# One change of tile shape in the batch's wrapped piece, scores ahead of the experts' products, later masks in 64x64 tiles

## The chip, the core and the metric

The kernel runs on one core of a Trainium2 chip. The metric is the device time of one execution in microseconds. TensorE (PE) does matmuls and transposes, VectorE (DVE), ScalarE (ACT) and GpSimd (POOL) work on tiles in SBUF and PSUM, SyncE (SP) issues DMA transfers. The engines run programs of their own and meet by semaphores.

## The reference, cut to what matters

The input is x of 4 batches x 512 tokens x 128 features. Two layers follow, each `x + s * silu(moe)`, where s comes from attention and moe from eight experts, both on the layer's normalised input:

```
# layer 0: 16 heads of 8, causal window of 64 back
masked   = (q k^T / sqrt(8)) * mask
fitness  = 1 / (denom * sum_t 1/denom),  denom = mean_s sigmoid(masked) + 0.5
attn     = softmax(masked * fitness + (1 - mask) * -1e10)
s        = (attn v) w_o + b_o
moe      = 2 * expert[max(top2)](xn)          # one expert per token, gelu
# layer 1: 16 heads of 8, overlapping windows of 64 tokens, one each 32 tokens
for each window: wo = softmax(q k^T * scale) v, blended linearly with the window before
s        = mlp(layernorm(ctx wproj + bproj + x)) + ...
moe      = expert[argmax(gates)](xn)           # relu
```

## The kernel before

**Layout.** The tokens of each batch are rolled by 16 places, so that layer 1's windows begin at multiples of 32; the last window of a batch thereby lies partly at its end and partly at its start. NU = 8 pieces of 64 tokens make a batch, B = 4. A piece of layer 1 holds two windows (w = 0, 1) for 16 heads as 8 pairs (pr) x 2 (par). A matmul's tile is the part of PE's array that it uses: 64x64 means 64 rows and 64 columns, so four such products can be placed on the array.

**The pipeline.** The program is written out by hand as periods p = 1 to 10 of 11 steps, s = at(p, k) = 11 p + k. In period p, layer 0's scores of batch p-1 run in steps 0 to 7 (one piece a step), and the logits of batch p-2 in steps 3 to 10 (u = k - 3); layer 1 does the same four periods later (scores of batch p-5, logits of p-6), and its MLP two after that. Each engine's program loops over p and k and calls the pieces of a step in one fixed order; this order is what the change edits. An instruction that waits holds up all that is behind it on its engine.

**A piece.** Layer 0's scores (`scores0`, masks at L613 for the first 128 queries and L615 for the others, products at L623) go into one of two slots of PSUM (SLOT, 1024 columns each). ACT takes their tanh (L950), DVE reduces the slot (gm, L1225), which frees it, and then the tanh's tile (tsum, L1228). `logits0` (L654 masks, L661 to L664 products) fills a slot, ACT's exp (L959) frees it, and PE weighs the values (`weigh0`, L679). Layer 1 has `scores1` (masks of the edges L743, products L749), freed by DVE's `reduce1` (L1329), and `logits1` (L769, L775), freed by the exp. The slots turn over all these units in a fixed order. The piece m = 7 of a batch in layer 1 holds the window that is wrapped: the products of its w = 1 are two, one of 32 rows at the batch's start and one of 32 at its end, in 64x32 tiles, where all others have 64x64. So a wrapped unit has 8 x (2 + 4) = 48 products, an ordinary one 32, and a wrapped one exists for the scores and the logits of each batch, eight in all.

**The experts.** Tokens are sorted by expert and go through twelve groups of two tiles for each layer (the last of one). A group takes three steps: in step s, PE turns the gathered rows (`pe_turn`, L377), ACT copies them (`act_turn`), PE multiplies them up (`pe_up`, L387); in s+1, DVE adds the bias (L422 in layer 0, L426 in layer 1), ACT takes the gelu (L413, layer 0 alone); in s+2, PE multiplies down (`pe_down`, L399), DVE adds its bias into ys (`vec_out`, L434), SP stores ys, and POOL loads the weights of the group after next (`load_weights`, L364, which waits for ys). Layer 0's groups start in steps (1,4), (1,6), (1,8), (1,10), (2,1), (2,3), (2,5), (2,7), (2,9), (3,0), (3,2), (3,4), layer 1's in every second step from (7,2) to (9,2).

**Other names.** `spread_rms` (L595) spreads the norms of q and k; `fold_biases` (L695 to L698) multiplies layer 1's layernorm biases into its weights, `keep_folded` on DVE (L1306 to L1311) copies the result, and `out_bias` (L704) uses it. `pick8b` (L1099) belongs to the routing of layer 1, which PE's count of routes (L541) waits for; moe (L1155) to the one-hots of its routes.

Of the kernel before, what the change touches and what calls it, by code (L numbers as in the profile page):

```python
# [12 lines left out]
P = 128  # L13
# [85 lines left out]
def block_kernel(nc, a, out, dbg):  # L99
    with ExitStack() as ctx:  # L100
# [403 lines left out]
        def parts64(m, w):  # L504

            lo = 64 * m + 32 * w
            return ((0, lo, 64),) if lo + 64 <= T else ((0, 0, 32), (32, lo, 32))

        def span128(row, u):

            if u > 0:
                return row[:, 64 * u - 64:64 * u + 64]
            return row.rearrange("p (a k) -> p a k", k=64)[:, 0:NU:NU - 1, :]

        def tensor_program(te):
# [82 lines left out]
            def scores0(b, n):  # L598
                t, hf = n // 2, n % 2
                place = PLACE["p1", 0, b, n]  # L600
                if n == 0:
                    te.wait_ge(f.qld, 96 * (b + 1))
                    te.wait_ge(*k_packed0(b))
                    if b < 2:
                        te.wait_ge(spare_in[b], 64)
                    if b == 0:
                        te.wait_ge(in_["masks"], 16)
                slots[place].take(te, f.mx, NU * b + n + 1)
                bank = [SLOT[place][:, 512 * par:512 * par + 512] for par in range(2)]
                for par in range(2):  # L610
                    r = slice(64 * par, 64 * par + 64)
                    if t == 0:
                        te.matmul(bank[par], identb, maskq[:, 0, :], start=True, stop=False, skip_group_check=True)  # L613
                    else:
                        te.matmul(bank[par], eyeb[r, :], maskq[r, 1, :], start=True, stop=False, skip_group_check=True)  # L615
                for blk in range(2):
                    q0 = t * P + 64 * blk
                    for j in range(4):
                        for par in range(2):
                            r = slice(64 * par, 64 * par + 64)  # L620
                            o = bank[par][64 * blk:64 * blk + 64, j * P:(j + 1) * P]
                            w_, k = Q0[b][r, 4 * hf + j, q0:q0 + 64], K0[b]
                            ins = te.matmul(o, w_, span128(k[r, 4 * hf + j, :], q0 // 64), start=False, stop=True, skip_group_check=True)  # L623
                ins.then_inc(f.sc1, 1)
# [102 lines left out]
            def scores1(b, m):  # L727
# [12 lines left out]
                if masked:  # L740
                    for par in range(2):
                        r = slice(64 * par, 64 * par + 2)
                        te.matmul(bank[par], shl[r, 0, :], edge[r, m // (NU - 1), :], start=True, stop=False, skip_group_check=True)  # L743
                for pr in range(8):
                    for w in range(2):
                        for par in range(2):
                            r = slice(64 * par, 64 * par + 64)
                            for to, lo, n in parts64(m, w):
                                ins = te.matmul(bank[par][64 * w + to:64 * w + to + n, 64 * pr:64 * pr + 64], q[r, pr, lo:lo + n],  # L749
                                                span64(k[r, pr, :], m, w), start=not masked, stop=True, skip_group_check=True)  # L750
                ins.then_inc(g1.sc1, 1)

            def turn_max(b):
# [4 lines left out]
            def logits1(b, m):  # L758
                place = PLACE["p2", 1, b, m]
                if m == 0:  # L760
                    te.wait_ge(g1.shld, 32 * (b + 1))
                    if b == 0:
                        te.wait_ge(g1.row, 32)
                slots[place].take(te, g1.p, NU * b + m + 1)
                bank = [SLOT[place][:, 512 * par:512 * par + 512] for par in range(2)]
                q, k = Q1[b], K1[b]
                for par in range(2):
                    r = slice(64 * par, 64 * par + 7)
                    te.matmul(bank[par], shl[r, {0: 1, NU - 1: 2}.get(m, 0), :], shp[r, m, :], start=True, stop=False, skip_group_check=True)  # L769
                for pr in range(8):  # L770
                    for w in range(2):
                        for par in range(2):
                            r = slice(64 * par, 64 * par + 64)
                            for to, lo, n in parts64(m, w):
                                ins = te.matmul(bank[par][64 * w + to:64 * w + to + n, 64 * pr:64 * pr + 64], k[r, pr, lo:lo + n],  # L775
                                                span64(q[r, pr, :], m, w), start=False, stop=True, skip_group_check=True)
                ins.then_inc(g1.sc2, 1)

            def weigh1(b, m):
# [62 lines left out]
            for p in PERIODS:  # L842
                b0, b1, c = p - 1, p - 5, p - 7
                for k in range(STEPS):
# [16 lines left out]
                        turn_fitness(b0)  # L861
                    if 0 <= b1 < B and k == 8:
                        turn_max(b1)
                    if s in GROUP:
                        ex.pe_turn(te, GROUP[s], edb)
                    if s - 2 in GROUP:
                        ex.pe_down(te, GROUP[s - 2], exb)
                    if 0 <= b0 < B and k < NU:
                        scores0(b0, k)
                    if 0 <= b1 < B and k < NU:  # L870
                        scores1(b1, k)
                    if 1 <= b0 + 1 < B:
                        if k < 2:
                            project0(b0 + 1, k)
# [18 lines left out]
                        sum_tokens(0)  # L893
                    if s == ROUTE_AT + 4:
                        sum_tokens(1)
                    if s == at(1, 6):
                        fold_biases()
                    if s == at(1, 7):
                        out_bias()
                    if 0 <= b1 < B and k in (2, 4):  # L900
                        values1(b1, k // 2 - 1)
                    if 0 <= b0 < B and k == 8:
# [11 lines left out]
                        weigh0(b0 - 1, u - 1)  # L914
                    if 0 <= b1 - 1 < B and u >= 1:
                        weigh1(b1 - 1, u - 1)
                    if k == STEPS - 1:
                        if 0 <= b0 - 1 < B:
                            weigh0(b0 - 1, NU - 1)
                        if 0 <= b1 - 1 < B:  # L920
                            weigh1(b1 - 1, NU - 1)

        def scalar_program(ac):
# [85 lines left out]
            for p in PERIODS:  # L1009
                b0, b1, c = p - 1, p - 5, p - 7  # L1010
                for k in range(STEPS):
# [2 lines left out]
                        exp(f, 0, b0 - 1, u)  # L1014
                    if 0 <= b1 - 1 < B and u >= 0:
                        exp(g1, 1, b1 - 1, u)
                    if s in GROUP:
                        ex.act_turn(ac, GROUP[s])
                    if 0 <= b0 < B and k < NU:
                        tanh(b0, k)  # L1020
                    if 1 <= b0 + 1 < B:
                        if k < 2:
                            keep_in0(b0 + 1, k)
# [27 lines left out]
        def vector_program(dv):  # L1051
# [366 lines left out]
            for p in PERIODS:  # L1418
                b0, b1, c = p - 1, p - 5, p - 7
                for k in range(STEPS):  # L1420
# [33 lines left out]
                    if 0 <= b1 - 2 < B and k < 2:  # L1454
                        for n in ((1,), (2, 3))[k]:
                            keep_out1(b1 - 2, n)
                    if s - 2 in GROUP:
                        ex.vec_out(dv, GROUP[s - 2])
                    if 0 <= b0 < B:
                        if k == 8:  # L1460
                            fitness(b0)
# [11 lines left out]
                        reduce0(b0, k)  # L1473
                    if 0 <= b1 < B and k < NU:
                        reduce1(b1, k)
                    if 0 <= b0 < B and k == 7:
                        inverse(b0)
                    for n in range(B):
# [13 lines left out]
                        one_hots()  # L1492
                    if s == ROUTE_AT + 4:
                        keep_tokens(1)
                    if s == at(1, 7):
                        keep_folded()
                        keep_out_bias()
                    if 0 <= c < B:
                        if k == 2:
# [371 lines left out]
```

## Time and profile before

| | before |
|---|---|
| time, median of 3 runs (lowest, highest) | 586.77 us (583.97, 587.67) |
| profiled execution, span | 579.27 us, 577.6 us |
| mean granted clock of PE | 0.790 |
| PE busy | 426.6 us (74%), 6346 instructions |
| PE weight loads | 302.9 us (52%) |
| DVE busy | 392.1 us (68%), 934 instructions |
| ACT busy | 209.8 us (36%) |
| POOL busy | 139.0 us (24%) |

The busy shares are means over stages of different kinds. The span runs from the first to the last instruction of the profiled execution. The granted clock is 1 at 2.4 GHz and 0.5 at 1.2 GHz. The chain of work is followed back from the last instruction, at each step to what released it; in it, "issue" is time in which an engine waited for nothing that the profile shows. In rows of the timeline, a pair of brackets at the end holds the engine's idle time ahead of the row and what ended it.

### The profile page before, as it was taken

To read this page: it belongs to the slowest core of one execution; us is meant where nothing else is said; L and a number is where in the kernel's file an instruction comes from. 1 tells how busy PE (TensorE), PEld (TensorE's weight loads), DVE (VectorE), ACT (ScalarE), POOL (GpSimd) and SP (SyncE) were. 2 spreads that over 40 slices of the span, in tenths; PEclk is the share of its full clock that TensorE was granted. 3 is DMA by queue.
4 is the path that set the end of the run, shared out by engine and by line. 5 is a ranking of instruction groups with operands and counts; after the bars stand their busy time and mean duration, and the time that the engine had idled before them with its cause. 6 is when DMAs were issued, how large, how long until landed. Compare 5 with 4: busy or idle time off the path is not lost.

```text
span 577.6 us, 15083 instructions
## 1 busy us (share of the span) xinstructions
PE 426.6 (74%) x6346; PEld 302.9 (52%) x6350; DVE 392.1 (68%) x934; ACT 209.8 (36%) x247; POOL 139.0 (24%) x161
## 2 busy tenths in 40 slices
PE   3568666786878576756679579588998778978736
PEld 1436565655657343424345256365686656875424
DVE  6778964887556978798774868883548445463256
ACT  2334413756347524341332332035410352108113
POOL 4204035322210020404232020213222522112622
PEclk9865979997887957665776775588798888989758
DMA  8863197555451052141621400543335434230102
GB/s 248 250 176 109 35 244 206 189 141 150 125 158 55 6 128 59 37 110 32 166 71 30 110 22 26 176 116 105 102 102 154 163 104 102 79 94 15 45 10 86
DMA packets 46935, 62.61 MB, mean 108 GB/s; under 512 B 9266, under 2 KB 38578, under 8 KB 46610
## 3 DMA queue, kind: packets, MB, share of 16 engines
q1 hardware_dynamic: 38612, 33.26, 20.9%
q0 software_dynamic: 8256, 28.40, 16.6%
q8 instruction: 50, 0.82, 0.6%
q14 instruction: 17, 0.14, 0.1%
HBM read 39.15 MB, written 6.55 MB: 79 GB/s over the span
## 4 chain that ended last, share of the span: by engine, by line
PE 47%; DVE 31%; issue 9%; ACT 8%; another core or an unknown queue 3%; POOL 1%; DMA 1%; SPq 0%; ACTq 0%; DVEq 0%
PE ps_turn L399 9%; PE ps_turn L387 5%; DVE tsum L1228 4%; DVE gm L1225 4%; PE ps_score L749 3%; PE ps_proj L679 3%; PE ps_score L810 3%; PE ps_proj L821 3%; PE ps_proj L792 3%; PE ps_score L775 2%; PE ps_proj L688 2%; DVE turned L1278 2%; ACT pT L959 2%; DVE left L314 2%
## 5 line engine op out<-in xcount | busy, mean ns | idle before, releaser
L959 ACT ACTIVATE pT<-ps_score 128x1024 f32<-128x1024 f32 x64 | 65.4, 1023 | 148.0 <-PE ps_score L775 68.9
L399 PE MATMUL ps_turn<-wblock,xn 128*128 128x128 f32 x368 | 56.2, 317 | 10.0 <-ACT xn L413 9.2
L356 POOL DMA_INDIRECT xg<-rows,token_of x46 | 45.8, 997 | 62.0 <-DVE token_of L1161 45.2
L364 POOL DMA_DIRECT2D wblock<-in_L_we x38 | 21.8, 575 | 160.4 <-issue 160.4
L399 PEld LDWEIGHTS ps_turn<-wblock,xn 128*128 128x128 f32 x368 | 53.3, 230 | 11.9 <-ACT xn L413 10.7
L950 ACT ACTIVATE pT<-ps_score 128x1024 f32<-128x1024 f32 x32 | 32.7, 1022 | 72.8 <-PE ps_score L623 70.2
L1329 DVE TENSOR_REDUCE gm<-ps_score 128x16 f32<-128x1024 f32 x32 | 39.0, 1218 | 23.9 <-PE ps_score L749 20.9
L1225 DVE TENSOR_REDUCE gm<-ps_score 128x8 f32<-128x1024 f32 x32 | 39.0, 1219 | 19.6 <-ACT pT L950 15.0
L387 PE MATMUL ps_turn<-xgT,wblock 128*128 128x128 f32 x368 | 48.9, 288 | 3.9 <-issue 3.9
L387 PEld LDWEIGHTS ps_turn<-xgT,wblock 128*128 128x128 f32 x368 | 45.6, 201 | 6.1 <-issue 5.7
L1535 POOL DMA_INDIRECT moe<-sorted_y,pos x32 | 31.7, 990 | 49.1 <-DMA sorted_y<-ys 29.4
L434 DVE TENSOR_TENSOR ys<-ps_turn,wblock 128x256 f32<-128x256 f32 (+1 forms) x24 | 9.9, 412 | 45.5 <-PE ps_turn L399 45.4
L1228 DVE TENSOR_REDUCE tsum<-pT 128x8 f32<-128x1024 f32 x32 | 38.7, 1208 | 0.0
L1278 DVE STREAM_TRANSPOSE turned<-ps_proj 128x512 f32<-128x512 f32 x32 | 22.7, 708 | 19.4 <-PE ps_proj L792 11.9
L679 PE MATMUL ps_proj<-pT,v 128*32 128x256 f32 x256 | 27.7, 514 | 6.1 <-DVE turned L1278 5.0
L792 PE MATMUL ps_proj<-pT,v 128*18 128x64 f32 x1024 | 27.6, 251 | 5.1 <-issue 3.0
L426 DVE TENSOR_SCALAR xn<-ps_turn,wblock 128x128 f32<-128x128 f32 x92 | 25.1, 342 | 5.2 <-PE ps_turn L387 4.5
L792 PEld LDWEIGHTS ps_proj<-pT,v 128*18 128x18 f32 x1024 | 19.5, 113 | 15.3 <-issue 11.6
L1515 POOL TENSOR_TENSOR rstd<-var,neghalf 128x8 f32<-128x8 f32 x4 | 6.7, 1675 | 75.4 <-DVE var L1070 75.4
L810 PE MATMUL ps_score<-sqk,third 128*128 128x512 f32 x32 | 20.4, 779 | 4.3 <-ACT pT L959 3.0
L654 PE MATMUL ps_score<-masks 64*128 64x512 bf16 x64 | 17.0, 479 | 5.0 <-ACT pT L959 2.8
L959 ACT ACT_TABLE_LOAD x14 | 18.0, 1283 | 4.7 <-remote 2.5
(280 smaller groups left out, 860.9 us busy)
## 6 DMA issues: line engine op xcount, KB each, us to landing
wblock<-in_L_we POOLq DMA_DIRECT2D x38, 578.0 KB
wblock<-in_L_we SPq DMA_DIRECT2D x8, 578.0 KB, 4.5
qT<-xs SPq DMA_DIRECT2D x24, 128.0 KB, 2.5
q2raw<-xn SPq DMA_DIRECT2D x24, 128.0 KB
sorted_y<-ys SPq DMA_DIRECT2D x22, 128.0 KB, 2.4
eq<-xs SPq DMA_DIRECT2D x18, 128.0 KB, 2.4
ek<-xl SPq DMA_DIRECT2D x18, 128.0 KB
rows<-xn SPq DMA_DIRECT2D x8, 256.0 KB
```

The source lines that it names most:

```text
L356: po.indirect_dma_start(out=xg[:, 2 * (g % 2) + n, :], out_offset=None, in_=rows[g // NG], in_offset=bass.IndirectOffsetOnAxis(ap=token_of ...
L387: ins = te.matmul(bank[:, c * P:(c + 1) * P], w1[:, 2 * (g % 2) + n, c * P:(c + 1) * P], xgT[:, n, :], start=True, stop=True)
L399: ins = te.matmul(EX[:, n * P:(n + 1) * P], hT[:, n, c * P:(c + 1) * P], w2[:, 2 * (g % 2) + n, c * D:(c + 1) * D], start=(c == 0), stop=( ...
L679: ins = te.matmul(o, v0[b % 2][:, u, 32 * g:32 * g + 32], pT[:, n % 2, par * 512 + hf * 256:par * 512 + hf * 256 + 256], start=True, stop= ...
L792: ins = te.matmul(o, v[:, b % 2, m, 18 * h:18 * h + 18], pT[:, n % 2, 64 * h:64 * h + 64], start=True, stop=True)
L810: te.matmul(SLOT[place][:, n * T:(n + 1) * T], W["L1_mw1"][:, ch * P:(ch + 1) * P], hxT[:, :], start=True, stop=True).then_inc(m1.up, 1)
L950: nc.scalar.activation(th[:, n % 2, :], SLOT[PLACE["p1", 0, b, n]], ACT.Tanh, scale=0.5).then_inc(f.th, 1)
L959: nc.scalar.activation(pT[:, n % 2, :], SLOT[PLACE["p2", L, b, u]], ACT.Exp).then_inc(s.p, 1)
L1225: nc.vector.tensor_reduce(gmx[b % 2][:, t, :].rearrange("p (a r) -> p a r", a=2)[:, :, 4 * hf:4 * hf + 4], SLOT[PLACE["p1", 0, b, n]].rear ...
L1228: nc.vector.tensor_reduce(tsum[:, t, :].rearrange("p (a r) -> p a r", a=2)[:, :, 4 * hf:4 * hf + 4], th[:, n % 2, :].rearrange("p (a j k) ...
L1278: nc.vector.transpose(turned[:, :], CT).then_inc(s.tb, 1)
L1329: nc.vector.tensor_reduce(gm[:, b % 2, :].rearrange("p (a m r) -> p a m r", a=2, m=NU)[:, :, m, :], SLOT[PLACE["p1", 1, b, m]].rearrange(" ...
```

## The change

1. A new function `by_shape(m)` gives the order of the products within a piece of layer 1. For the wrapped piece, w is the outer loop and pr the inner; for the others nothing changes.
2. On PE, `scores0` and `scores1` are called ahead of `pe_turn` and `pe_down`. On ACT, `tanh` is called ahead of `act_turn`. On DVE, `vec_out` is called behind the reduces and the pieces around them.
3. The masks of layer 0's scores, behind the first 128 queries, are written by four matmuls in 64x64 tiles in place of two in 64x128, and the loops over j and blk are exchanged.
4. `fold_biases` is called in (1,5) and not (1,6), `keep_folded` in (1,6) and not (1,7); `out_bias` stays in (1,7) but moves behind `pe_up` and `weigh0`.

```diff
+        def by_shape(m):
+            if m == NU - 1:
+                return [(pr, w) for w in range(2) for pr in range(8)]
+            return [(pr, w) for pr in range(8) for w in range(2)]
...  scores0
-                        te.matmul(bank[par], eyeb[r, :], maskq[r, 1, :], start=True, stop=False, skip_group_check=True)
-                for blk in range(2):
-                    q0 = t * P + 64 * blk
-                    for j in range(4):
+                        for blk in range(2):
+                            te.matmul(bank[par][64 * blk:64 * blk + 64, :], eyeb[r, 64 * blk:64 * blk + 64], maskq[r, 1, :],
+                                      start=True, stop=False, skip_group_check=True)
+                for j in range(4):
+                    for blk in range(2):
+                        q0 = t * P + 64 * blk
...  scores1, and logits1 alike
-                for pr in range(8):
-                    for w in range(2):
-                        for par in range(2):
+                for pr, w in by_shape(m):
+                    for par in range(2):
...  PE's program
+                    if 0 <= b0 < B and k < NU:
+                        scores0(b0, k)
+                    if 0 <= b1 < B and k < NU:
+                        scores1(b1, k)
                     if s in GROUP:
                         ex.pe_turn(te, GROUP[s], edb)
                     if s - 2 in GROUP:
                         ex.pe_down(te, GROUP[s - 2], exb)
-                    if 0 <= b0 < B and k < NU:
-                        scores0(b0, k)
-                    if 0 <= b1 < B and k < NU:
-                        scores1(b1, k)
...
-                    if s == at(1, 6):
+                    if s == at(1, 5):
                         fold_biases()
-                    if s == at(1, 7):
-                        out_bias()
...  behind weigh1
+                    if s == at(1, 7):
+                        out_bias()
...  ACT's program
+                    if 0 <= b0 < B and k < NU:
+                        tanh(b0, k)
                     if s in GROUP:
                         ex.act_turn(ac, GROUP[s])
-                    if 0 <= b0 < B and k < NU:
-                        tanh(b0, k)
...  DVE's program
-                    if s - 2 in GROUP:
-                        ex.vec_out(dv, GROUP[s - 2])
...
                         reduce1(b1, k)
+                    if s - 2 in GROUP:
+                        ex.vec_out(dv, GROUP[s - 2])
...
+                    if s == at(1, 6):
+                        keep_folded()
                     if s == at(1, 7):
-                        keep_folded()
                         keep_out_bias()
```

On PE, in period 7 at the end of batch 2's scores of layer 1, the wrapped piece begins with two masks of the edges (L743, in the changed kernel L751). Names in brackets are semaphores waited for. Before:

```order
L743 MATMUL ps_score<-edges 128x512 [waits m_hidden]
L743 MATMUL ps_score<-edges 128x512
L749 MATMUL ps_score<-kT,xnT 64x64 x2
L749 MATMUL ps_score<-kT,xnT 32x64 x4
L749 MATMUL ps_score<-kT,xnT 64x64 x2
L749 MATMUL ps_score<-kT,xnT 32x64 x4
```

There are eight such pairs of rows. With the change there is one:

```order
L751 MATMUL ps_score<-edges 128x512 [waits m_hidden]
L751 MATMUL ps_score<-edges 128x512
L756 MATMUL ps_score<-kT,xnT 64x64 x16
L756 MATMUL ps_score<-kT,xnT 32x64 x32
L798 MATMUL ps_proj<-pT,v 18x64 [waits a1_probs]
```

The same 48 products stand in two runs of one shape each, not in sixteen.

On PE, period 2, step 5: the logits of batch 0, an experts' group that is turned (L377) and another that is multiplied down (L399), the scores of batch 1, and the spread of the norms (L595). Before:

```order
L664 MATMUL ps_score<-q2raw,kT 128x64 x16
L377 MATMUL ps_turn<-first,xg 128x128 [waits x_biased,x_rows_in_ring0]
L377 MATMUL ps_turn<-first,xg 128x128
L399 MATMUL ps_turn<-wblock,xn 128x128 [waits x_biased,x_hidden]
L399 MATMUL ps_turn<-wblock,xn 128x128 x7
L615 MATMUL ps_score<-masks 128x512 [waits a0_max]
L615 MATMUL ps_score<-masks 128x512
L623 MATMUL ps_score<-ek,eq 64x128 x16
L595 MATMUL ps_proj<-rmsn,spread 128x128 [waits a0_q_normalised]
```

With the change:

```order
L672 MATMUL ps_score<-q2raw,kT 128x64 x16
L622 MATMUL ps_score<-masks 64x512 [waits a0_max]
L622 MATMUL ps_score<-masks 64x512 x3
L631 MATMUL ps_score<-ek,eq 64x128 x16
L377 MATMUL ps_turn<-first,xg 128x128 [waits x_biased,x_rows_in_ring0]
L377 MATMUL ps_turn<-first,xg 128x128
L399 MATMUL ps_turn<-wblock,xn 128x128 [waits x_biased,x_hidden]
L399 MATMUL ps_turn<-wblock,xn 128x128 x7
L601 MATMUL ps_proj<-rmsn,spread 128x128 [waits a0_q_normalised]
```

Masks and scores stand ahead of the experts' products, and the masks are four.

On DVE, the same step: the experts' output (ys), the two reduces of the scores, and the bias of the group that was multiplied up. Before:

```order
L434 TENSOR_TENSOR ys<-ps_turn,wblock 128x256 [waits x_stored_ring1,x_down]
L1225 TENSOR_REDUCE gm<-ps_score 128x2x4 [waits a0_tanh]
L1228 TENSOR_REDUCE tsum<-pT 128x2x4
L422 TENSOR_TENSOR xn<-ps_turn,wblock 128x512 [waits x_down,x_up]
L422 TENSOR_TENSOR xn<-ps_turn,wblock 128x512 [waits x_up]
```

With the change:

```order
L317 TENSOR_TENSOR xs<-left,xs 128x512 [waits a0_q_parts]
L1231 TENSOR_REDUCE gm<-ps_score 128x2x4 [waits a0_tanh]
L1234 TENSOR_REDUCE tsum<-pT 128x2x4
L434 TENSOR_TENSOR ys<-ps_turn,wblock 128x256 [waits x_stored_ring1,x_down]
L422 TENSOR_TENSOR xn<-ps_turn,wblock 128x512 [waits x_down,x_up]
L422 TENSOR_TENSOR xn<-ps_turn,wblock 128x512 [waits x_up]
```

The output ys stands behind the two reduces and still ahead of the bias.

## Rows read from the trace of the kernel before

**Rows 1.** The page's chain of work, share of the span by engine.

```profile
PE 47%; DVE 31%; issue 9%; ACT 8%; another core or an unknown queue 3%; POOL 1%; DMA 1%; SPq 0%; ACTq 0%; DVEq 0%
```

**Rows 2.** Chain in order of time, wrapped units: start us, us, what, instructions.

```profile
303.25 2.56 PE ps_score L749 x38
...
345.82 2.65 PE ps_score L749 x45
...
411.22 2.78 PE ps_score L749 x47
...
427.64 2.29 PE ps_score L775 x48
...
501.74 2.49 PE ps_score L775 x48
```

**Rows 3.** Timeline of PE, wrapped units: start us, us, line, names, tile, shapes.

```profile
306.31 0.60 PE L749 MATMUL ps_score<-ek,qT 64*32 64x64 bf16 x8 [0.50 <-issue]
...
357.07 2.98 PE L775 MATMUL ps_score<-qT,ek 64*64 64x64 bf16 x48
...
543.39 2.80 PE L775 MATMUL ps_score<-qT,ek 64*32 64x64 bf16 x46 [0.51 <-issue]
```

**Rows 4.** Timeline of PE, two ordinary units of layer 1.

```profile
374.35 0.64 PE L749 MATMUL ps_score<-kT,xnT 64*64 64x64 bf16 x32
...
385.50 0.45 PE L775 MATMUL ps_score<-eq,pT 64*64 64x64 bf16 x32
```

**Rows 5.** Stretches: from:to, length, engines' busy us, PE's clock, DMA share, GB/s.

```profile
374.30:375.00 0.70, 0.69 (x33) 0.51 (x32) 0.67 (x2) 0.00 (x0) 0.00 (x0) 0.50 0.00 0
385.40:386.00 0.60, 0.60 (x35) 0.46 (x34) 0.60 (x2) 0.00 (x0) 0.00 (x0) 1.00 0.10 33
303.20:306.90 3.70, 3.20 (x51) 2.04 (x49) 0.29 (x1) 1.02 (x1) 1.83 (x2) 0.50 0.24 58
...
411.20:414.00 2.80, 2.80 (x54) 1.85 (x56) 0.00 (x0) 1.81 (x2) 0.00 (x0) 0.56 0.19 67
```

**Rows 6.** Timeline of DVE and PE, behind two wrapped units.

```profile
347.24 0.29 DVE L1099 TENSOR_TENSOR pick8b<-second,pickA 128x128 f32<-128x128 f32 x1
...
362.98 0.80 PE L554 MATMUL ps_turn<-left,moe 128*128 128x46 bf16 x16 [2.93 <-DVE moe L1155]
```

**Rows 7.** Timeline of period 2, step 5: PE, ACT and DVE.

```profile
118.38 0.44 PE L377 MATMUL ps_turn<-first,xg 128*128 128x128 f32 x2
...
118.66 1.95 PE L399 MATMUL ps_turn<-wblock,xn 128*128 128x128 f32 x16
...
120.54 0.39 PE L615 MATMUL ps_score<-masks 64*128 64x512 bf16 x2
...
121.23 1.16 PE L595 MATMUL ps_proj<-rmsn,spread 128*128 128x128 f32 x8
...
121.38 1.02 ACT L950 ACTIVATE pT<-ps_score 128x1024 f32<-128x1024 f32 x1 [0.89 <-PE ps_score L623]
...
122.22 1.95 PE L387 MATMUL ps_turn<-xgT,wblock 128*128 128x128 f32 x16
...
122.43 1.23 DVE L1225 TENSOR_REDUCE gm<-ps_score 128x8 f32<-128x1024 f32 x1 [1.37 <-ACT pT L950]
...
124.70 1.28 DVE L422 TENSOR_TENSOR xn<-ps_turn,wblock 128x512 f32<-128x512 f32 x2
```

**Rows 8.** Waits, 95 to 190 us: who waits for whom, sum us, times, longest.

```profile
DVE ys L434 <- PE ps_turn L399: 17.6, 8, 3.9
...
PE ps_turn L399 <- ACT xn L413: 8.6, 5, 2.4
```

**Rows 9.** Timeline of PE, the output's bias of layer 1.

```profile
76.00 0.77 PE L704 MATMUL ps_proj<-third,fold 128*128 128x128 f32 x2 [5.50 <-DVE fold L1311]
```

**Rows 10.** Timeline, weights of an experts' group of layer 1 and their use.

```profile
446.14 0.56 POOL L364 DMA_DIRECT2D wblock<-in_L_we  x1 [0.58 <-issue]
...
451.97 3.28 PE L387 MATMUL ps_turn<-xgT,wblock 128*128 128x128 f32 x16 [1.75 <-issue]
```

More of the change, by code:

```diff
@@ L743, in scores1 @@
                         te.matmul(bank[par], shl[r, 0, :], edge[r, m // (NU - 1), :], start=True, stop=False, skip_group_check=True)
-                for pr in range(8):
-                    for w in range(2):
-                        for par in range(2):
[L747 to L750, printed above, removed]
+                for pr, w in by_shape(m):
+                    for par in range(2):
+                        r = slice(64 * par, 64 * par + 64)
+                        for to, lo, n in parts64(m, w):
+                            ins = te.matmul(bank[par][64 * w + to:64 * w + to + n, 64 * pr:64 * pr + 64], q[r, pr, lo:lo + n],
+                                            span64(k[r, pr, :], m, w), start=not masked, stop=True, skip_group_check=True)
                 ins.then_inc(g1.sc1, 1)
@@ L769, in logits1 @@
                     te.matmul(bank[par], shl[r, {0: 1, NU - 1: 2}.get(m, 0), :], shp[r, m, :], start=True, stop=False, skip_group_check=True)
[L770 to L776, printed above, removed]
+                for pr, w in by_shape(m):
+                    for par in range(2):
+                        r = slice(64 * par, 64 * par + 64)
+                        for to, lo, n in parts64(m, w):
+                            ins = te.matmul(bank[par][64 * w + to:64 * w + to + n, 64 * pr:64 * pr + 64], k[r, pr, lo:lo + n],
+                                            span64(q[r, pr, :], m, w), start=False, stop=True, skip_group_check=True)
                 ins.then_inc(g1.sc2, 1)
```

## The prediction

> **What bounds the kernel now.** I read the page's shares of the chain of work first [rows 1]: PE has 47% of it, DVE 31%, "issue" (an engine that stands still without waiting for anything the profile shows) 9%. So neither engine is the bound throughout. PE is where much small work lies close together, DVE where a step of layer 0 passes from scores to reduces to the bias. An edit that shortens PE's work counts only in the stretches where the chain runs over PE.
>
> Then I followed the chain in order of time and looked for the wrapped piece (the last of a batch's eight pieces of layer 1, scores at L749, logits at L775). There are eight such units, two for each batch. Six lie on the chain: one from 303.25 to the end of its last products at 306.91 (3.66 us, with a gap of 0.50 in it), one of 2.65 at 345.82, one of 2.78 at 411.22, and three of 2.29 to 2.49 between 427.64 and 501.74, of which the first and the last are shown [rows 2, 3]. The timeline shows the other two, 2.98 and 2.80 us [rows 3]. An ordinary unit of 32 products takes 0.45 us in a stretch with a granted clock of 1.00 (2.4 GHz) and 0.64 in one of 0.50 (1.2 GHz) [rows 4, 5]. A wrapped one has only 16 products more.
>
> Last I read one step of layer 0 in the timeline (period 2, step 5), and the waits of layer 0 between 95 and 190 us [rows 7, 8].
>
> **Part 1: the wrapped piece, one change of shape.** Before, every pair of heads goes through two products in 64x64 tiles and four in 64x32 tiles: 16 runs, 15 changes. 32 products of one shape cost 0.45, so 48 would cost 0.68. The 2.29 of [rows 2] leaves 1.61 for 15 changes, 0.11 us each. After, one change remains: 0.68 + 0.11 = 0.79, call it 0.8 at the full clock and 0.8 x 0.64/0.45 = 1.14 at half of it. The gain by unit:
> - 303, at a clock of 0.50 [rows 5]: 3.66 to 1.14 with the gap of 0.50 kept, so 2.0 is gained.
> - 345: 2.65, but only 0.9 counts. The next work on PE needs pick8b, which DVE ends at 347.24 + 0.29 = 347.53 [rows 6], while the unit now ends at 348.47.
> - 411, at a clock of 0.56 [rows 5]: 2.78 to 1.14, 1.6.
> - The three at full clock: 1.5, 1.5 and 1.7 (2.49 - 0.8): 4.7.
> - 357: nothing. It ends at 360.05; PE's next product waits until 362.98 for DVE's moe, 2.93 us [rows 6].
> - 543: not on the chain, between 0 and 2.0; I take 1.0, the middle.
>
> Sum 10.2. Less 2.0: the gap of 0.50 inside the unit at 303 has no releaser [rows 3]; it stands where PE is through its instructions fast, and the new unit is faster still. Four more such gaps are 2.0; none or sixteen (two for each unit, 8.0) are the bounds. Net 8.2, between 2 and 10.
>
> A rule speaks against this term. The row shows 32 products in 0.45 us, 14 ns from one to the next [rows 4]. The Trainium skill ("TensorE: Matmul & The Clock Gate", section "Wait — 56ns, not 53.3ns?") says that start to start never falls below about 25 ns however few columns a matmul has. By it 48 products would take 1.2 us and a unit 1.3, and the sum would lose 0.5 in each of six units, 3.0 us (an estimate from that page's figure). The trace disagrees here; where products go to four tiles in turn, as these do, the row decides.
>
> **Part 2: scores ahead of the experts' products.** In layer 0, eight steps have both scores and an experts' down product. In the one of [rows 7], PE goes through turn and down 118.38 to 120.54 (2.16), scores to 121.23 (0.69), the spread to 122.22 (0.99), up to 124.17 (1.95). The tanh must wait for the scores and gm for the tanh; gm and tsum fill DVE from 122.43 to 124.70, when the bias begins, which ends at 125.98. With scores first, they end at 119.07, tanh about 120.2, gm and tsum near 122.7, and ys, which now stands ahead of them, comes behind. DVE is free at about 123.1; but the bias also needs up, which PE reaches no earlier than now (2.16 + 0.69 + 0.99 + 1.95 is the same sum). Up still ends near 124.2, the second half of the bias (0.64) at 124.85. So at most 1.1 us is gained in this step, not 2.2. Then PE is the bound.
>
> Bounds for all: 0, if PE's order only changes and nothing of its work goes; and 17.6, all that DVE waits for down in ys over this stretch [rows 8]. I take 0.6 a step, between 0 and 1.1: 8 x 0.6 = 4.8. It comes also from PE's own wait for the gelu at L399, 8.6 us in 5 [rows 8]: scores now lie in front of it and cover some. A new wait takes a part back: scores need the slot that gm of an earlier piece frees, and turn, down and up are then queued behind it.
>
> In layer 1 the move gains nothing: PE has its work back to back there, and its order alone changes. It can cost: ys goes behind reduce1, so the next weights are asked for later. That is the slower rival below. I take 0, with bounds of -3 and +2 for small shifts.
>
> **Part 3: folded biases a step earlier.** PE waits 5.50 us for the copy of the fold ahead of L704 [rows 9]. That wait goes. What is late next is DVE, which made that copy only behind its own earlier pieces and has the same work after. In its place PE's fold in step 5 waits for the normalised k, which DVE gives at about the time that it gives it now, with scores, turn and down behind it. Between -1 and +3 us; I take 0.5, near nothing.
>
> **Part 4: masks in 64x64 tiles.** 24 units get four masks for two (48 more matmuls of 512 columns), but the masks then have the tile shape of the products. The two masks take 0.39 now, with a change of shape behind [rows 7]. Gone: 24 changes of 0.11, 2.6 us. Added: if four tiles work at once, nothing; if two after two, 24 x 0.2 = 4.8. Between -2.2 and +2.6; I take +1.0, since the 64x64 products of [rows 4] show tiles that overlap.
>
> **The sum.** 8.2 + 4.8 + 0.5 + 1.0 + 0 = 14.5 us. The profiled execution took 579.27 us (span 577.6), so 564.8 in its terms. The median of the runs shown is 586.77, 7.5 above it; on that I put the prediction: 586.77 - 14.5 = 572.3.
>
> **The rivals.**
> - Scores ahead gives nothing, as PE has the same work and was the bound. For: up ends at the same time in the step of [rows 7]. Against: DVE's 17.6 us of waits for down [rows 8]. 572.3 + 4.8 = 577.1.
> - The gaps without releaser eat the wrapped piece: PE isn't given its small products fast enough. For: 0.50 in the unit at 303, and 0.51 in front of that at 543 [rows 3]. Against: the ordinary unit runs 32 products in 0.45 without one. Net 2 in place of 8.2, with 8 us of gaps: 572.3 + 6.2 = 578.5. Together with the first rival: about 583.
> - Slower: ys stands behind the reduces (2.3 us in the step of [rows 7]), so the weights of the group after next are asked for later. For: they are late once as it is. POOL issues them at 446.14, and up at 451.97 has then stood 1.75 us without a releaser [rows 10]. With 1.5 us in each of layer 1's twelve groups it costs 18: 572.3 + 18 + 4.8 (nothing from part 2) = 595. It decides from 9.7 us on (what is left of the sum without part 2), which is seven groups at 1.4. Against: elsewhere in layer 1 up mostly finds its weights there.
>
> **How the numbers follow.** Forecast 0.56; scores ahead gives nothing 0.15; gaps 0.12; both 0.08; slower rival 0.09. The forecast's own range is 564 to 577: all of part 2 at 1.1 a step, no gaps and the full gain in masks (4.0 + 2.0 + 1.6 more) at one end, nothing from part 2 at the other. Two in ten left out, mostly beyond the upper end, give 562 to 584. One per cent, about what a measurement of this kernel can tell from no change, is 5.9 us: faster below 580.9, slower above 592.6. The forecast, the first rival and most of the gaps lie below 580.9: 0.56 + 0.15 + 0.07 = 0.78. Within: 0.05 + 0.08 = 0.13. Slower: 0.09.
>
> **What would show it.** Wrapped units of 0.8 to 1.3 us, with 16 products in one row and 32 in the next; where they stay near 2, part 1 falls. In a step of layer 0, the tanh right behind the scores, ys no longer waiting for down, gm shortly before it, and the bias ended by up; if DVE's waits only move to up (L387), the first rival holds. No 5.50 in front of the out bias. Four masks within 0.4 us. New waits of scores for gm, or up waiting longer and more often for weights in layer 1, would make the forecast wrong.

## The result, and the profile after

| | before | changed |
|---|---|---|
| time, median of 10 runs (lowest, highest) | 584.63 us (582.05, 589.22) | 576.64 us (572.47, 581.93) |
| ratio, 95% interval | | 0.9847 (0.9806 to 0.9888) |
| profiled execution, span | 579.27, 577.6 us | 570.65, 569.0 us |
| PE busy | 426.6 us, 74% | 407.1 us, 72% |
| DVE busy | 392.1 us, 68% | 392.8 us, 69% |

The ratios, here and below, leave out runs more than 1.5% above the fastest of their kernel, among them 581.93 and 580.77 us of the changed kernel; the medians in this table are over all ten.

On the 586.77 us of the forecast, the ratio is a gain of 9.0 us, where 14.5 were forecast: 577.8 for 572.3, inside the range of 562 to 584. PE's busy time is 19.5 us less, the span 8.6. Not all of the 19.5 is work saved: the granted clock was 0.802 here and 0.790 before, and a second profile of the changed kernel (e10 below, at 0.784) has 415.6 us of PE, 11.0 less than before. The page's chain, answering [rows 1]:

```profile
PE 48%; DVE 30%; issue 10%; ACT 8%; another core or an unknown queue 3%; POOL 1%; DMA 1%; SPq 0%; DVEq 0%; ACTq 0%
```

**The wrapped units.** In the changed kernel's timeline of PE (start us, us, line, names, tile, shapes, instructions, idle ahead) they answer to [rows 2] and [rows 3]. A unit is named by its start in the trace before. The first row is that of 427, the next three are one unit, that of 303, and the last two are one, that of 543:

```profile
426.49 0.78 PE L781 MATMUL ps_score<-eq,pT 64*64 64x64 bf16 x48
...
304.73 1.21 PE L756 MATMUL ps_score<-ek,qT 64*64 64x64 bf16 x36
306.41 0.28 PE L756 MATMUL ps_score<-ek,qT 64*32 64x64 bf16 x5 [0.47 <-issue]
307.87 0.30 PE L756 MATMUL ps_score<-ek,qT 64*32 64x64 bf16 x7 [1.17 <-issue]
...
534.16 0.24 PE L781 MATMUL ps_score<-qT,ek 64*64 64x64 bf16 x1
534.86 1.32 PE L781 MATMUL ps_score<-qT,ek 64*64 64x64 bf16 x47 [0.46 <-issue]
```

Four units stand at 0.78, a fifth at 0.88, where the forecast had 0.8. In the chain in order of time, the unit at 427.64 took 2.29 until the next instruction [rows 2]; now it takes

```profile
426.56 0.71 PE ps_score L781 x48
```

So 14 changes of shape less are 1.58 us less, 0.113 each, at a granted clock of 1.00 in both. The order of the heads alone is not what cost: an ordinary unit goes through them in the old order, without a change of shape, in 14 ns a product [rows 4]. The Trainium skill ("TensorEngine Tiling (Array Packing)", section "Key Properties") says that a change of the tiling mode drains the engine; the trace agrees in that each change has a price, the drain itself it does not show. The 25 ns from start to start of the Trainium skill ("TensorE: Matmul & The Clock Gate", section "Wait — 56ns, not 53.3ns?"), weighed in the forecast, do not hold here: 48 products in 0.78 are 16 ns each.

The unit at 303 hardly gained: from 3.66 us to 3.44 (304.73 to 308.17), because two gaps without a releaser, 0.47 and 1.17, lie in it. The one at 357 ends earlier for nothing, as forecast: PE then stands until DVE's moe, 7.86 us for the 2.93 of [rows 6].

```profile
354.16 0.78 PE L781 MATMUL ps_score<-qT,ek 64*64 64x64 bf16 x48
...
362.80 0.79 PE L560 MATMUL ps_turn<-left,moe 128*128 128x46 bf16 x16 [7.86 <-DVE moe L1161]
```

**The gaps.** Waits of PE without a releaser in layer 1's small products, before and after (sum us, times, longest):

```profile
PE ps_proj L792 <- issue: 3.0, 8, 0.5
PE ps_score L749 <- issue: 2.5, 5, 0.5
PE ps_score L775 <- issue: 2.4, 5, 0.5
```

```profile
PE ps_proj L798 <- issue: 4.3, 10, 1.1
PE ps_score L781 <- issue: 4.1, 9, 0.5
PE ps_score L756 <- issue: 3.3, 6, 1.2
```

From 7.9 us in 18 to 11.7 in 25: 3.8 more, where the forecast took off 2.0. But one execution says little here. With the wrapped piece alone the same three rows sum to 10.2 in 23 (e1) and 9.4 in 22 (e12), so 2.3 and 1.5 more; and e5, whose layer 1 is that of before, has 10.8 in 22.

**A step of layer 0.** The step of [rows 7] in the changed kernel's timeline:

```profile
126.37 0.41 PE L622 MATMUL ps_score<-masks 64*64 64x512 bf16 x4
126.61 0.39 PE L631 MATMUL ps_score<-ek,eq 64*64 64x128 bf16 x16
...
127.29 1.02 ACT L965 ACTIVATE pT<-ps_score 128x1024 f32<-128x1024 f32 x1
...
128.21 1.02 ACT L956 ACTIVATE pT<-ps_score 128x1024 f32<-128x1024 f32 x1
...
129.27 1.23 DVE L1231 TENSOR_REDUCE gm<-ps_score 128x8 f32<-128x1024 f32 x1
...
131.53 0.42 DVE L434 TENSOR_TENSOR ys<-ps_turn,wblock 128x256 f32<-128x256 f32 x1
131.87 0.68 DVE L422 TENSOR_TENSOR xn<-ps_turn,wblock 128x512 f32<-128x512 f32 x1
132.00 1.16 PE L387 MATMUL ps_turn<-xgT,wblock 128*128 128x128 f32 x8 [1.06 <-DVE ys L434]
...
133.20 0.69 DVE L422 TENSOR_TENSOR xn<-ps_turn,wblock 128x512 f32<-128x512 f32 x1 [0.66 <-PE ps_turn L387]
```

The scores are on PE by 127.00, but the tanh (L956) doesn't follow: ACT has the logits' exp (L965) in front of it until 128.3. Before, that exp (L959) ran from 119.19 to 120.21, just where the forecast put the tanh. And the second tile of up waits 1.06 us for ys: it is written where down left its result, and ys, now behind the reduces, reads that late. The step takes 126.37 to 133.89, 7.5 us, as long as before (118.38 to 125.98, 7.6). Here the forecast had 1.1 us of gain.

Waits from 95 to 190 us, answering [rows 8]:

```profile
DVE xn L422 <- PE ps_turn L387: 6.5, 11, 2.0
...
PE ps_score L622 <- DVE gm L1231: 4.0, 3, 3.0
...
PE ps_turn L399 <- ACT xn L413: 3.4, 3, 1.8
...
DVE ys L434 <- PE ps_turn L399: 2.3, 1, 2.3
```

The wait of ys for down is nearly gone (17.6 to 2.3), that of PE for the gelu down by more than half. In their place DVE waits for up, and the scores wait for gm.

**The fold.** In the chain in order of time of the changed kernel:

```profile
68.43 0.67 DVE k L1221
...
69.23 0.98 PE ps_proj L703 x4
...
76.36 1.99 PE ps_turn L387 x16
...
84.14 4.75 issue
88.89 3.60 PE ps_turn L387 x16
```

The wait of 5.50 ahead of the out bias [rows 9] is gone, but the fold itself now stands on the chain, behind the normalised k. It held PE 4.22 us, where it had held it 0.58. The first row is from the kernel before, the others from the changed one:

```profile
66.03 0.58 PE L695 MATMUL ps_proj<-third 128*128 128x1 f32 x4 [0.58 <-DVE k L1215]
...
69.23 0.98 PE L703 MATMUL ps_proj<-third 128*128 128x1 f32 x4 [4.22 <-DVE k L1221]
...
76.19 2.15 PE L387 MATMUL ps_turn<-xgT,wblock 128*128 128x128 f32 x16
...
88.89 3.59 PE L387 MATMUL ps_turn<-xgT,wblock 128*128 128x128 f32 x16 [4.75 <-issue]
```

The second group's up starts 76.19 - 59.54 = 16.7 us behind the first's, before 67.59 - 56.54 = 11.1. The third's then waits 4.75 us. POOL issued the last part of its weights at 79.99, 8.9 us ahead of that up; before, at 71.45, 9.1 us ahead of 80.59. So this up is late by as much as the issue of its weights, which waits for ys; that it waits for their landing is argued from this, not shown.

### The profile page after: what moved, and what is told of

Same layout as the page of the kernel before. It is cut to its first block, busy times and chain, and to the rows that moved or that the text cites. A ratio compares the mean times of both kernels' runs of the same rounds, so it can differ in the third digit from the quotient of the medians.

```text
span 569.0 us, 15181 instructions
## 1 busy us (share of the span) xinstructions
PE 407.1 (72%) x6393; PEld 294.7 (52%) x6398; DVE 392.8 (69%) x934; ACT 208.8 (37%) x247; POOL 139.1 (24%) x161
## 4 chain that ended last, share of the span: by engine, by line
PE 48%; DVE 30%; issue 10%; ACT 8%; another core or an unknown queue 3%; POOL 1%; DMA 1%; SPq 0%; DVEq 0%; ACTq 0%
PE ps_turn L387 7%; PE ps_turn L399 7%; DVE gm L1231 3%; DVE tsum L1234 3%; PE ps_proj L798 3%; PE ps_score L816 3%; PE ps_proj L827 3%; PE ps_proj L687 2%; PE ps_proj L696 2%; ACT pT L965 2%; DVE turned L1284 2%; DVE left L314 2%; PE ps_score L781 2%; DVE gm L1335 1%
## 5 line engine op out<-in xcount | busy, mean ns | idle before, releaser
L965 ACT ACTIVATE pT<-ps_score 128x1024 f32<-128x1024 f32 x64 | 65.4, 1024 | 140.8 <-PE ps_score L672 59.9
L387 PE MATMUL ps_turn<-xgT,wblock 128*128 128x128 f32 x368 | 51.1, 293 | 11.2 <-issue 9.0
L399 PE MATMUL ps_turn<-wblock,xn 128*128 128x128 f32 x368 | 52.1, 301 | 6.7 <-ACT xn L413 4.8
L956 ACT ACTIVATE pT<-ps_score 128x1024 f32<-128x1024 f32 x32 | 32.7, 1022 | 64.8 <-PE ps_score L631 60.9
L387 PEld LDWEIGHTS ps_turn<-xgT,wblock 128*128 128x128 f32 x368 | 47.5, 206 | 15.0 <-issue 11.7
L399 PEld LDWEIGHTS ps_turn<-wblock,xn 128*128 128x128 f32 x368 | 49.5, 216 | 8.2 <-ACT xn L413 5.7
L1284 DVE STREAM_TRANSPOSE turned<-ps_proj 128x512 f32<-128x512 f32 x32 | 22.7, 708 | 20.2 <-PE ps_proj L798 14.5
L687 PE MATMUL ps_proj<-pT,v 128*32 128x256 f32 x256 | 26.2, 486 | 3.8 <-DVE turned L1284 1.7
L422 DVE TENSOR_TENSOR xn<-ps_turn,wblock 128x512 f32<-128x512 f32 x23 | 15.7, 687 | 14.4 <-PE ps_turn L387 8.9
L622 PE MATMUL ps_score<-masks 64*64 64x512 bf16 x96 | 11.2, 457 | 15.8 <-DVE gm L1231 15.8
```

Source lines behind the costliest of these rows:

```text
L387: ins = te.matmul(bank[:, c * P:(c + 1) * P], w1[:, 2 * (g % 2) + n, c * P:(c + 1) * P], xgT[:, n, :], start=True, stop=True)
L399: ins = te.matmul(EX[:, n * P:(n + 1) * P], hT[:, n, c * P:(c + 1) * P], w2[:, 2 * (g % 2) + n, c * D:(c + 1) * D], start=(c == 0), stop=( ...
L687: ins = te.matmul(o, v0[b % 2][:, u, 32 * g:32 * g + 32], pT[:, n % 2, par * 512 + hf * 256:par * 512 + hf * 256 + 256], start=True, stop= ...
L956: nc.scalar.activation(th[:, n % 2, :], SLOT[PLACE["p1", 0, b, n]], ACT.Tanh, scale=0.5).then_inc(f.th, 1)
L965: nc.scalar.activation(pT[:, n % 2, :], SLOT[PLACE["p2", L, b, u]], ACT.Exp).then_inc(s.p, 1)
L1284: nc.vector.transpose(turned[:, :], CT).then_inc(s.tb, 1)
```

## The experiments

Ratios are to the kernel before on the same chip. "To the last reduce" is the time from the start of the first up (PE L387) to that of layer 0's last gm on DVE, from one profiled execution each. For the kernel before these two rows are

```profile
56.54 1.96 PE L387 MATMUL ps_turn<-xgT,wblock 128*128 128x128 f32 x16
...
254.37 1.21 DVE L1225 TENSOR_REDUCE gm<-ps_score 128x8 f32<-128x1024 f32 x1
```

and the time is 197.8 us. In the changed kernel it is 196.9 (59.54 to 256.40).

| kernel | ratio (95%) | in us of 586 | to the last reduce |
|---|---|---|---|
| e1, wrapped piece alone | 0.9860 (0.9805 to 0.9915) | -8.2 | 199.5 |
| e12, the same on another chip | 0.9882 (0.9829 to 0.9936) | -6.9 | 197.7 |
| e2, scores ahead alone | 0.9889 (0.9828 to 0.9949) | -6.5 | 192.2 |
| e3, fold alone | 1.0020 (0.9981 to 1.0059) | +1.2 | 201.3 |
| e5, masks alone | 1.0016 (0.9980 to 1.0053) | +0.9 | 202.9 |
| changed kernel | 0.9847 (0.9806 to 0.9888) | -9.0 | 196.9 |
| e10, the same on another chip | 0.9869 (0.9805 to 0.9933) | -7.7 | 198.1 |
| e4, changed, fold put back | 0.9740 (0.9688 to 0.9792) | -15.2 | 194.2 |
| e11, the same, beside e10 | 0.9783 (0.9734 to 0.9833) | -12.7 | 195.1 |

How far the last column can be trusted: up to that reduce e1, e9 and e12 run the program of the kernel before, and the four have 197.1 (e9) to 199.5 us. The one execution of e5 has 202.9, and yet its twelve timed runs are as fast as before.

One cause was not separated. The mean granted clock of the runs that the ratios count is 0.775 for the kernel before on each of three chips and 0.774 to 0.776 in e3 and e5, but 0.777 to 0.793 in the kernels that are faster (e4 0.790, e11 0.788). Whether a part of the gains comes through the clock, or the clock from the gains, no run here shows.

**e1 and e12: the wrapped piece alone.** `by_shape` and the two loops over it, as in the diff above, on the kernel before.

> The kernel before with the new order of the wrapped piece alone. By the prediction's part 1 (8.2 us net: units of 0.8 to 1.2 us, some new gaps): ratio about 0.986, with the wrapped units each below 1.5 us in the timeline. By the rival 'gaps eat it': units as short, but 2 us or less gained (ratio 0.997 or more), and about 6 us more of gaps without a releaser ahead of L749, L775 and L792.

> The kernel before with the new order of the wrapped piece alone, again, beside the one with layer 1's order as well: 0.986 by the prediction's part 1, and 131 to 135 us from the first to the last up of layer 1.

Measured -8.2 and -6.9 us; the forecast's term was 8.2. Six of the eight units stand at 0.78 us. The time from the first to the last up of layer 1 came out as 132.5 and 128.9 us for one and the same kernel, the second below what was expected.

**e2: the scores ahead alone.**

```diff
+                    (scores0, scores1)          # PE
                     (pe_turn, pe_down)
-                    (scores0, scores1)
+                    (tanh)                      # ACT
                     (act_turn)
-                    (tanh)
-                    (vec_out)                   # DVE
                     (fitness ... reduce0, reduce1)
+                    (vec_out)
```

> The kernel before with the scores ahead alone (PE, ACT and vec_out on DVE). By the prediction's part 2: 4.8 us gained (ratio 0.992). By the first rival (PE has the same work): 0 (ratio 1.00), with DVE's waits for down at ys gone over into waits for up. By the slower rival (ys later, so the weights later): over 1.00, with several waits of 1 to 5 us without a releaser ahead of L387.

Measured -6.5 us, between -3.0 and -10.1; forecast 4.8 of gain. Its trace has 5.6 us less to the last reduce of layer 0:

```profile
58.70 2.36 PE L387 MATMUL ps_turn<-xgT,wblock 128*128 128x128 f32 x16
...
250.89 1.21 DVE L1225 TENSOR_REDUCE gm<-ps_score 128x8 f32<-128x1024 f32 x1
```

The first rival, no gain, falls. Ahead of L387 there are waits as the slower rival named them, 5.9 us in 4 (two above 1 us), but they don't decide.

Where the 5.6 us arise can be read from the starts of gm in the two traces. The first two rows are from the kernel before, the others from e2, each time period 2, step 6 and period 3, step 4:

```profile
130.48 1.22 DVE L1225 TENSOR_REDUCE gm<-ps_score 128x8 f32<-128x1024 f32 x1
...
187.79 1.23 DVE L1225 TENSOR_REDUCE gm<-ps_score 128x8 f32<-128x1024 f32 x1 [1.59 <-ACT pT L950]
...
134.96 1.22 DVE L1225 TENSOR_REDUCE gm<-ps_score 128x8 f32<-128x1024 f32 x1
...
184.16 1.23 DVE L1225 TENSOR_REDUCE gm<-ps_score 128x8 f32<-128x1024 f32 x1 [2.22 <-ACT pT L950]
```

This stretch takes 57.3 us before and 49.2 in e2, 8.1 less. Where it begins e2 is 2.3 us behind (134.96 - 58.70 for 130.48 - 56.54), and behind it nothing is added. In the changed kernel and in e4 it is 6.9 and 8.3 less; in e1, e3, e5, e9 and e12, with the old order in layer 0, it is within 0.5 of before. It is also where DVE waited longest for down: 14.5 of the 17.6 us of [rows 8] lie between 130 and 190. Which instruction's wait sets the pace there is not shown.

**e3: the fold alone.**

```diff
-                    if s == at(1, 6): fold_biases()          # PE
-                    if s == at(1, 7): out_bias()
+                    if s == at(1, 5): fold_biases()
...
+                    if s == at(1, 7): out_bias()             # behind weigh1
-                    if s == at(1, 7): keep_folded()          # DVE
+                    if s == at(1, 6): keep_folded()
```

> The kernel before with the fold in (1,5) and the out bias at the end of (1,7) alone. By the prediction's part 3: 0.5 us gained, at most 1 lost (ratio 0.998 to 1.002). By the theory read from the trace of the changed kernel (the fold stands in step 5 behind k's normalising, with scores, turn, down and up queued behind it, and the weights late in turn): 4 to 6 us lost (ratio 1.007 to 1.010), with a wait of about 4 us at the fold for k, and up in step (1,6) later by about 5 us.

Timed, +1.2 us, between -1.1 and +3.5: not the 4 to 6 read from the changed kernel's trace. The wait itself is there word for word, and the second up is as late (76.71 - 59.27 = 17.4 us behind the first):

```profile
59.27 2.01 PE L387 MATMUL ps_turn<-xgT,wblock 128*128 128x128 f32 x16
...
68.76 0.98 PE L695 MATMUL ps_proj<-third 128*128 128x1 f32 x4 [4.22 <-DVE k L1215]
...
76.71 2.05 PE L387 MATMUL ps_turn<-xgT,wblock 128*128 128x128 f32 x16
```

That is 6.4 us more than the 11.05 of before, of which 3.4 are left at the last reduce of layer 0 in this one execution. The interval of the timed runs holds the 0.5 of gain that was forecast as well, so e3 by itself does not decide.

**e4 and e11, with e10: the fold put back in the changed kernel.** The diff of e3 the other way round, on the changed kernel.

> The changed kernel with the fold, its copy and the out bias where they were before. By the prediction's part 3: 0.5 us slower than the changed kernel (ratio to before about 0.985). By the theory that the early fold costs: 4 to 6 us faster than the changed kernel (ratio to before 0.975 to 0.978), but with the wait of 5 us at the out bias back.

> The changed kernel with the fold, its copy and the out bias where they were before, again. If the early fold costs 1%: 0.974, and 11 us from the first to the second up of layer 0. If by chance: as the changed kernel.

> The changed kernel again, beside the same with the fold put back. If the early fold costs 1% in it: 0.984, and 16 to 17 us from the first to the second up of layer 0. If the two were apart by chance of the chip: within 0.3% of the next.

On one chip e11 is 0.0086 below e10, 5.0 us (half the interval of the difference, worked out from the two shown as independent, is about 0.008). e4 and the changed kernel, on two chips, are 0.0107 apart. With 0.974 and 0.978 the kernel with the fold put back is ahead of the kernel before and of the changed one; e6, e7 and e8 can't be told from it. The wait at the out bias is back in its trace, and the second up is 68.05 - 56.77 = 11.3 us behind the first:

```profile
56.77 2.90 PE L387 MATMUL ps_turn<-xgT,wblock 128*128 128x128 f32 x16
...
68.05 1.18 PE L387 MATMUL ps_turn<-xgT,wblock 128*128 128x128 f32 x8
...
79.60 0.77 PE L712 MATMUL ps_proj<-third,fold 128*128 128x128 f32 x2 [5.16 <-DVE fold L1317]
```

To the last reduce it is 2.7 and 3.0 us less than in the changed kernel's two traces. So the traces put the early fold at about 3 us in layer 0, the timed pair at 5.0, alone it was timed at 1.2; the intervals overlap, and how much of about 1 to 6 us it costs stays open.

**e5: the masks alone.** The four masks and the exchanged loops of the diff above, on the kernel before.

> The kernel before with the masks of the later scores in four 64x64 tiles alone. By the prediction's part 4: 1.0 us gained (ratio 0.998), between 0.9955 (changes of shape saved, masks at once) and 1.004 (masks two after two). By the two single edits and the changed kernel without the early fold (0.986, 0.989 and 0.974): nothing left for the masks, 1.00.

Nothing that can be measured: +0.9 us, between -1.2 and +3.1, so the forecast's 1.0 of gain is not excluded. PE does get through a unit faster: from the first mask to the first product 0.24 us in the changed kernel (126.37 to 126.61), before 0.32 (69.74 to 70.06 in period 1). That is some 2 us of PE's time over 24 units, and it didn't reach the end; PE's waits of the scores for gm are as long as before, 10.7 us for 10.2.

**e6: ys ahead of the reduces again.** e4 with `vec_out` on DVE where it was before.

> The changed kernel with the fold where it was before, and with ys (vec_out) ahead of the reduces on DVE again. By the slower rival (ys behind the reduces makes the weights late): faster than with ys behind (ratio to before under 0.970), and the waits without a releaser ahead of L387 go from 6.8 us back to about 4. By part 2 (DVE must not wait for down): slower, 0.978 to 0.982, with ys waiting for down for over 30 us in all.

0.9786 (0.9736 to 0.9835), beside 0.974 and 0.978 with ys behind: no difference that the intervals can tell, for either side. In its trace ys waits again, but DVE waits less for up, 95 to 190 us:

```profile
DVE ys L434 <- PE ps_turn L399: 21.0, 7, 5.0
...
DVE xn L422 <- PE ps_turn L387: 0.4, 2, 0.2
```

To the last reduce it takes 194.7 us, for 194.2 in e4. In e4 the two waits are 0.5 and 10.4. About half of what DVE doesn't wait for at ys it waits for at the bias.

**e7: the out bias in (2,6).** e4, with `out_bias` and `keep_out_bias` in a later step.

> The changed kernel with the fold and its copy where they were before, and the out bias in (2,6), a step whose engines have other work. If the wait of 5.2 us ahead of the out bias is on the path: 3 to 5 us faster than with it (ratio 0.966 to 0.969). If what is late next, the reciprocal ahead of the fitness on DVE, takes its place: as with it (0.974), and the wait appears ahead of L637.

0.9803 (0.9742 to 0.9864): not faster. The wait of 5.2 us is gone from its trace (0.8 left ahead of L712), and hardly any came in its place at L637 (6.8 us in 2, in e4 6.5). Other waits did: in e7 down then waits 1.46 us for the gelu and takes 3.78 for e4's 2.95, and up waits 2.40 without a releaser. The spread of the fitness (L648) starts 30.7 us behind the first up in both traces (87.09 - 56.36 and 87.48 - 56.77). So taking this wait away gains nothing that can be measured.

**e8 and e9: layer 0 and layer 1 apart.** e8 is e4 with layer 1's scores behind the experts' products and its ys ahead of the reduces; e9 is e1 with the new order in layer 1 alone.

> The changed kernel with the fold where it was before, and with layer 1's order of before: its scores behind the experts' products on PE, its ys ahead of the reduces on DVE; only layer 0 keeps the new order. By part 2 (all of the gain in layer 0, nothing in layer 1): 0.974, as with both. If the new order costs in layer 1 (weights asked for later): faster, 0.967 to 0.970. If layer 1 gains too: slower, 0.978 or more.

> The kernel before with the new order of the wrapped piece and, in layer 1 alone, the scores ahead of the experts' products on PE and ys behind the reduces on DVE (layer 0, masks and fold as before). By the prediction (scores ahead gains nothing in layer 1): as the wrapped piece alone, 0.986. By the theory from the stage times (127 us from the first to the last up of layer 1 where both edits are in, 132 to 134 with the wrapped piece alone, 142 with the order alone): 0.976, and a stage of 126 to 128 us.

e8: 0.9814 (0.9746 to 0.9881), unclear against e4. e9: 0.9862 (0.9813 to 0.9911), beside 0.9882 for e12 on the same chip: the order of layer 1 is worth nothing that can be measured, as the forecast had it. The theory from stage times that e9 was to test falls; it was built on single executions, which differ by 3.6 us in that stage for the same kernel (e1, e12), and by 6.3 for the changed one (127.5, and 133.8 in e10).

## Why the prediction was right, and where it missed

**Part 1, the wrapped piece: right but for one unit.** 8.2 us forecast, 8.2 and 6.9 measured alone. Of its steps, the 0.8 us of a unit, the 0 at 357 and the 1.5 each at 427 and 480 held (2.36 to 0.78). 411 gave 2.0 for the 1.6 (2.85 to 0.88), at a clock of 0.82 and not 0.56. At 345 it also held: PE's next work starts on pick8b, 348.55 + 0.29 = 348.84 in the changed kernel. The 2.0 at 303 did not: "with the gap of 0.50 kept" was wrong, since the gaps in it became 1.64, and 0.2 was gained. For all the gaps 2.0 were taken off; with this edit alone they grew by 2.3 and 1.5, less than two executions differ whose layer 1 is the same (7.9 before, 10.8 in e5). The rival by which they eat the whole piece falls, as it left a gain of 2.

**Part 2, scores ahead: the size held, the step by which it was reached did not.** 4.8 forecast, 6.5 measured; that the size came out is luck in part. The 1.1 us of the worked step is not there: the forecast let the tanh follow the scores at once, and had no wait of up for ys. It also counted eight steps with scores and a down product, where the list of the groups' steps gives nine. What the traces do show is in the waits, ys for down 17.6 to 2.3, and that the gain arises between period 2, step 6 and period 3, step 4 (e2). Which wait earns it there was not settled. That layer 1 gains nothing held (e9).

**Part 3, the fold: this step failed.** "In its place PE's fold in step 5 waits for the normalised k, which DVE gives at about the time that it gives it now" named the right wait and then priced it at nothing. In the kernel before, the fold sits at 66.03 and k comes at 65.88, so the fold waits 0.58. That k would come at the same time was right: 9.3 us behind the start of the first up before, 9.5 in the changed kernel (68.34 + 0.74 - 59.54). But before, turn, down and scores of the next step stood ahead of the fold and filled PE's time until then. Moved one step ahead the fold waits 4.22, with all these and up behind it, and the next weights issued later in turn. The forecast was 0.5 us of gain, from -1 to +3. Measured in the changed kernel it is a loss of 5.0 us on one chip and 6.2 across two; alone, 1.2 of loss, whose interval holds the forecast too. And the 5.50 that was to be saved brings nothing when it goes, though the chain before runs through it:

```profile
75.70 0.17 DVE fold L1311
75.87 0.14 issue
76.00 0.77 PE ps_proj L704 x2
```

Other waits take its place (e7).

**Part 4, the masks: +1.0 forecast, nothing measured.** The unit is shorter by 0.1 us. The interval, 1.2 of gain to 3.1 of loss, holds the forecast too; that PE's time there is not what the end waits for is argued from the waits for gm, not shown.

**The sum.** Without part 3 the forecast is 14.0 us; the kernel with the fold put back gained 15.2 and 12.7. The 5.5 us by which the whole fell short are about the difference between those kernels and the changed one (6.2 and 5.0). That the rest adds up so well is luck in part: part 2 gave more than its 4.8, the masks not measurably anything. Of the slower rival a part appears: waits without a releaser ahead of L387 went from 3.9 us in 2 to 9.0 in 5.

```profile
PE ps_turn L387 <- issue: 9.0, 5, 4.8
```

But in layer 1, where the rival put them, they are 2.7 us in 3 (1.75 in 1 before), not 1.5 in each group. The largest, 4.75 us, comes with the fold: with it put back none is above 2.53 (6.8 us in 5 in e4, 8.9 in 5 in e11), and with ys ahead of the reduces as well 3.8 are left in 4 (e6), with no gain in time to be measured.

## What to carry to other kernels

Put products of one tile shape together: here each change of shape cost 0.11 us, eight times the step from one small product to the next. Before moving a small job to an earlier place "because its wait is long", look at what its new place waits for and what is queued behind it; here taking away a wait of 5 us gained nothing that could be measured, as others came in its place, and a wait of 4 us with up and a load of weights behind it did cost. Price a moved step by every other engine's queue at its new place: here ACT's exp and the reader of a shared PSUM tile stood in the way.

## What the runs showed of the hardware that was not expected

The start of the first up lay between 56.54 and 59.98 us in the profiled executions of before, e1, e3, e9 and e12, whose programs are the same up to there, so a single span carries some 3 us of chance from the start alone. Of the gaps without a releaser in layer 1's small products many had nearly one length: 13 of 18 before lay between 0.41 and 0.52 us, 13 of 25 in the changed kernel between 0.43 and 0.51, as here:

```profile
411.21 0.26 PE L781 MATMUL ps_score<-eq,pT 64*64 64x64 bf16 x5 [0.49 <-issue]
```

Over all profiled executions there are 16 to 23 of them with the old order of the wrapped piece (before, e2, e3, e5) and 22 to 27 with the new one, so faster products have more of them, but not in each pair of executions. What they wait for the trace doesn't say, and no run here was made to tell.
